# Third graph layer of a four-layer GNN: node stages five slots behind a pair's last edge, dense units from the fifth cycle on

## What was changed

The lag of the node stages goes from eight slots to five, so that no stage of the last pair but one is left for the tail. The dense units start one cycle earlier; the looped cycles stay 42, and two cycles are written out behind them, not one. In these the units reach 28 and not 14, so that the tail has 70 units and not 84. TensorE takes a unit one slot later in its cycle, and VectorE adds it up one slot later. VectorE waits for the last message sum ahead of the tail.

```diff
-LAG = CYCLE // 2
+LAG = 5
...
-DENSE_FROM = 6
+DENSE_FROM = 5
 LOOPED = (CYCLES - DENSE_FROM) // SPAN
+LAST_CYCLES = CYCLES + 1 - DENSE_FROM - LOOPED * SPAN
+LOOP_UNITS = LAST_CYCLES * UNITS
...
-TAIL_UNITS = BLOCKS - UNITS
+TAIL_UNITS = BLOCKS - LOOP_UNITS
 TAIL_STATIC = TAIL_UNITS - 6 * STRIPS
 DONE_TILE = SLOT * (CYCLE + LAG - 2)
...
             if j >= LAG:
                 node(c - 1, j - LAG)
-            elif j < NODE_STAGES - LAG:
-                node(c - 2, j + LAG)
+            elif j + CYCLE - LAG < NODE_STAGES:
+                node(c - 2, j + CYCLE - LAG)
...
-            for j in range(CYCLE):
-                slot(CYCLES, j)
-                unit(LOOPED, 0, j, 0, LOOPED)
-                node_at(node, CYCLES, j)
+            for i in range(LAST_CYCLES):
+                for j in range(CYCLE):
+                    slot(DENSE_FROM + LOOPED * SPAN + i, j)
+                    unit(LOOPED, i, j, 0, LOOPED)
+                    node_at(node, DENSE_FROM + LOOPED * SPAN + i, j)
...
         def tail_node(node, t):
-            if t < NODE_STAGES - LAG:
-                node(HALF_B - 2, t + LAG)
-            elif t < 2 * NODE_STAGES - LAG:
-                node(HALF_B - 1, t - (NODE_STAGES - LAG))
+            if t < NODE_STAGES:
+                node(HALF_B - 1, t)
...
                 def summed(g, i, j, part, first):
-                    n = j - 1
+                    n = j - 2
...
+                dve.wait_ge(S("l2_added"), 2 * EVEN)
                 for t in range(TAIL_STATIC):
                     tail_node(node, t)
                     last_unit(t, t)
...
                 def unit(g, i, j, part, first):
-                    if j < UNITS:
-                        w, group, v = unit_of(g, i, j, part)
+                    n = j - 1
+                    if 0 <= n < UNITS:
+                        w, group, v = unit_of(g, i, n, part)
...
-                        node_unit(j % 2, w, NODE["strip"][:, j % 2, :, :, :], group)
+                        node_unit(n % 2, w, NODE["strip"][:, n % 2, :, :, :], group)
```

More of the change, by code:

```diff
@@ L427, in tail_unit @@
         def tail_unit(t):
-            w, v = t + (LOOPED * BLOCKS + UNITS), t + UNITS
+            w, v = t + (LOOPED * BLOCKS + LOOP_UNITS), t + LOOP_UNITS
             if isinstance(t, int) and v < BLOCKS // 2:
                 return w, LOOPED * 2, v
-            return w, LOOPED * 2 + 1, t + (UNITS - BLOCKS // 2)
+            return w, LOOPED * 2 + 1, t + (LOOP_UNITS - BLOCKS // 2)
         def tail_node(node, t):
-            if t < NODE_STAGES - LAG:
-                node(HALF_B - 2, t + LAG)
-            elif t < 2 * NODE_STAGES - LAG:
-                node(HALF_B - 1, t - (NODE_STAGES - LAG))
+            if t < NODE_STAGES:
+                node(HALF_B - 1, t)
         def finish(sp):
@@ L695, in last_strip @@
                     elif t >= STRIPS - 2:
-                        sp.wait_ge(S("l3_unit"), LOOPED * BLOCKS + UNITS + (t - STRIPS) + 3)
+                        sp.wait_ge(S("l3_unit"), LOOPED * BLOCKS + LOOP_UNITS + (t - STRIPS) + 3)
                     load_strip(strips[k], 1, group, v).then_inc(S(f"l3_last{k}"), 16)
@@ L2505, in unit @@
                 def unit(g, i, j, part, first):
-                    if j < UNITS:
-                        w, group, v = unit_of(g, i, j, part)
-                        pe.wait_ge(S(f"l3_strip{j % 2}"), g * (8 * BLOCKS) + i * (8 * UNITS) + (j // 2 + 1) * 16)
-                        if part == 0 or (part == 1 and j < UNITS // 2):
+                    n = j - 1
+                    if 0 <= n < UNITS:
+                        w, group, v = unit_of(g, i, n, part)
+                        pe.wait_ge(S(f"l3_strip{n % 2}"), g * (8 * BLOCKS) + i * (8 * UNITS) + (n // 2 + 1) * 16)
+                        if part == 0 or (part == 1 and n < UNITS // 2):
                             pe.wait_ge(S("l3_pair"), g * SPAN + (SRC_G + 1) // 2)
@@ L2542, in _ @@
                 for t in range(TAIL_STATIC):
-                    if t == BLOCKS // 2 - UNITS:
+                    if t == BLOCKS // 2 - LOOP_UNITS:
                         pe.wait_ge(S("l3_pair"), HALF_B)
```

## What the kernel has to compute

```python
# 12,500 nodes, 64 features; 400,000 edges, sorted by destination
h = relu(layernorm(x)); x = x + L0(h, edges)          # max over edge messages
h = relu(layernorm(x)); x = x + L1(h, edges)          # two mean aggregations
h = relu(layernorm(x)); x = x + L2(h, edges, attr)    # "third layer", below
h = relu(layernorm(x)); x = x + segment_sum(h[src], dst, 12500)   # fourth layer
# L2:
m   = relu(concat[x[row], attr] @ W1 + b1) @ W2 + b2
agg = scatter_mean(m, col)
out = relu(concat[x, agg] @ W3 + b3) @ W4 + b4
```

## Where the time went without the edit

| what | value |
|---|---|
| median of 3 runs | 10024.83 us (10020.95 to 10031.43) |
| the profiled execution | 10023.46 us, span 10021.6 us |
| TensorE (PE), matmul busy | 7850.4 us, 78% |
| VectorE (DVE) busy | 6213.6 us, 62% |
| GpSimd (POOL) busy | 6085.5 us, 61% |
| ScalarE (ACT) busy | 2637.3 us, 26% |
| chain that ended last | POOL 47%, issue 24%, PE 19%, DMA 5%, DVE 4% |

### Its profile

The page is one execution under the profiler, slowest core; times in us unless marked ns, Lnnn a source line. Parts: engine busy times, 40 slices in busy tenths (PEclk is TensorE's granted clock), DMA queues, the critical chain, the costliest instruction groups (busy, mean ns, idle before and its releaser), DMA issues.

```text
span 10021.6 us, 217123 instructions
## 1 busy us (share of the span) xinstructions
PE 7850.4 (78%) x63586; PEld 6556.1 (65%) x63586; DVE 6213.6 (62%) x13048; ACT 2637.3 (26%) x6050; POOL 6085.5 (61%) x6411
## 2 busy tenths in 40 slices
PE   5666666666666666699999998888888888888888
PEld 4444444444444444499999987777777777777777
DVE  8888888888888888710022124465566565655566
ACT  2444444444444444200010001111111111111110
POOL 3777777777777777600000017777777777777773
PEclk8777777777777777799999985577778888788778
DMA  4666666666666666799999972355555555555557
GB/s 116 189 196 193 190 188 197 193 181 194 197 193 188 192 198 189 226 348 360 361 350 378 378 289 66 91 144 147 146 146 147 147 147 147 145 147 145 147 147 236
DMA packets 1111595, 1998.78 MB, mean 199 GB/s; under 512 B 424417, under 2 KB 833695, under 8 KB 1062576
## 3 DMA queue, kind: packets, MB, share of 16 engines
q1 hardware_dynamic: 879006, 1667.53, 48.8%
q0 software_dynamic: 205584, 317.44, 14.1%
q10 hardware_dynamic: 26626, 9.63, 0.4%
HBM read 1557.17 MB, written 436.69 MB: 199 GB/s over the span
## 4 chain that ended last, share of the span: by engine, by line
POOL 47%; issue 24%; PE 19%; DMA 5%; DVE 4%; POOLq 1%; DVEq 0%; ACT 0%; ACTq 0%; SPq 0%
POOL rows L758 27%; POOL rows L835 19%; PE ps L2314 15%; DMA rows<-r_table,idx 3%; POOL big L827 1%; DMA rows<-q_table,idx 1%; PE ps L2500 1%; DVE act L1714 1%; DVE big L1213 0%; DMA ring<-adjacency 0%; DVE l_part L1907 0%; PE ps L2422 0%; DVE oh_hot L1418 0%; PE ps L2478 0%; DVE oh L1299 0%
## 5 line engine op out<-in xcount | busy, mean ns | idle before, releaser
L758 POOL DMA_INDIRECT rows<-q_table,idx x3125 | 2954.6, 945 | 1012.5 <-issue 941.2
L835 POOL DMA_INDIRECT rows<-r_table,idx x3128 | 2964.7, 948 | 961.1 <-issue 916.7
L2478 PE MATMUL ps<-act,oh 128*128 128x128 f32 x6256 | 1202.5, 351 | 583.8 <-DVE big L1875 557.2
L2314 PE MATMUL ps<-big,ring 128*128 128x192 bf16 x18144 | 1582.2, 246 | 12.6 <-DMA ring<-adjacency 12.1
L2314 PEld LDWEIGHTS ps<-big,ring 128*128 128x128 bf16 x18144 | 1549.7, 98 | 22.7 <-DMA ring<-adjacency 12.8
L2478 PEld LDWEIGHTS ps<-act,oh 128*128 128x128 f32 x6256 | 1015.9, 247 | 733.0 <-DVE big L1875 655.8
L1714 DVE TENSOR_TENSOR act<-ps,rows 128x512 f32<-128x512 f32 x782 | 540.6, 691 | 1472.4 <-DMA rows<-r_table,idx 1296.9
L2192 PE MATMUL ps<-oh_hot,oh_low 128*128 128x196 bf16 x6272 | 993.4, 293 | 560.4 <-DVE oh_hot L1418 552.8
L914 ACT CAST xh<-ps 128x784 f32 (+1 forms) x1568 | 1308.6, 835 | 350.6 <-PE ps L2192 314.5
L1418 DVE TENSOR_TENSOR oh_hot<-ps,codes 128x1568 bf16<-128x1568 f32 x784 | 1381.5, 1762 | 0.0
L1029 ACT ACTIVATE act<-act 128x512 f32<-128x512 f32 x782 | 492.5, 630 | 3313.6 <-DVE act L1714 3304.6
(11 more groups left out here) (276 smaller groups left out, 7256.4 us busy)
## 6 DMA issues: line engine op xcount, KB each, us to landing
ring<-adjacency SPq DMA_DIRECT2D x202, 1792.0 KB, 8.7
big<-adjacency SPq DMA_DIRECT2D x626, 448.0 KB, 7.8
ring<-adjacency SPq DMA_DIRECT2D x188, 1344.0 KB, 8.3
adjacency<-xh SPq DMA_DIRECT2D x196, 896.0 KB
adjacency<-xh SPq DMA_DIRECT2D x196, 672.0 KB
rel_row<-edge_rel SPq DMA_DIRECT2D x391, 256.0 KB
scan_table<-big SPq DMA_DIRECT2D x391, 256.0 KB
big<-p_table SPq DMA_DIRECT2D x1564, 48.0 KB
```

The source lines that it names most:

```text
L758: nc.gpsimd.indirect_dma_start(out=rows0[:, s, k, :], out_offset=None, in_=q_table, in_offset=bass.IndirectOffsetOnAxis(idx[:, s, k:k + 1] ...
L835: nc.gpsimd.indirect_dma_start(out=rows[:, s, k, :], out_offset=None, in_=r_table, in_offset=bass.IndirectOffsetOnAxis(idx[:, s, k:k + 1], ...
L2314: ins = mm(ps[:, k // 2, 0:3 * width], RING["adj"][:, k // 2, source, :], source_pieces(source), start=source == begin, stop=source == end)
L2478: ins = mm(ps[:, 4 + s % 2, 0:HID], L2E["oh"][:, s, k, :], L2E["act"][:, s, k, :], start=k == 0, stop=k == SLOT - 1)
```

## Timing with the edit

About level: a run takes 0.14% less time than it did.

| | median (us) | runs | lowest to highest |
|---|---|---|---|
| before | 10024.81 | 38 | 10018.28 to 10031.44 |
| after | 10010.95 | 38 | 10003.00 to 10015.58 |

The ratio is 0.9986, with a 95% interval from 0.9981 to 0.9991: the kernel is 13.9 us faster, a little over 0.1% (13.6 ± 1.4 us by the means). The profiled execution took 10010.86 us, its span is 10009.0 us (10021.6 us before).

A forecast was written before the change was run, and what follows sets the result against it. GpSimd's gathers were taken to bound the loop, so the gain lies in the tail: 16.8 us for units plus 1.5 for node stages minus 2 for a later start, about 16 us less. Forecast 10008 us, range 10001 to 10016 us.

The forecast's parts named there:

- The smaller terms of the sum: In the tail: 1 to 2 us less for three node stages fewer, against a start about 2 us later.
- units cost nothing in the loop: Looped cycles: GpSimd's gathers, not TensorE, bound them, so fourteen units in one more cycle should cost nothing.
- The unit term: Tail, where strips stream from HBM: fourteen units fewer at 1.2 us a unit make 16.8 us less.
- The 1 to 2 us for the node stages: Tail's first units: they carry three node stages fewer, put at 1 to 2 us less.
- the tail starts 2 us later: End of last cycle: its final unit lies between the last two message sums, delaying last sum and first strip about 2 us.
- the last gather stays near 9886 us: End of the loop: with units free there and node-stage moves unseen, the last gather should stay near 9886 us.
- a dense cycle at half clock could overrun its 80 us: Newly dense cycle: TensorE at half clock overruns by about 23 us, giving 10032 us; given little chance.

## Afterwards

### Why the prediction was right

The time after is 10010.95 us, where 10008 us was forecast (10001 to 10016 us), and the change is under 0.2%, as was held likeliest. The main cause of the outcome is that fourteen dense units left the tail, where each costs its time, for cycles that the gathers bound, where they cost next to none. With the lag of five and the later slots of the change, but those units left in the tail, the kernel took 10028.15 us, with them moved 10010.95 us; with the units at their old slots in both kernels, the same step went from 10023.97 to 10005.83 us. By the means that is 16.5 ± 1.9 and 18.7 ± 2.3 us. The smaller terms of the sum were off, or can't be told from nothing.

**That units cost nothing in the loop, because the gathers bound it.** This held. The newly dense cycle had 71.5 us of matmul work in 80 us, where it had 62.9 us before, and took 80.4 us from its first gather to the next cycle's, against 80.0 us. The gathers' stretch, from the first to the last, grew with the fourteen units by 0.6 us from one trace to the other with the units at their old slots and by -0.4 us with them one slot later, so by nothing that can be told from chance.

**That the tail falls by 14 units at 1.2 us, 16.8 us, and by 1 to 2 us for three node stages fewer.** The tail fell by 18.0 us in the traces, from 123.3 to 105.3 us. The unit term was about right: 16.8 us lies within both intervals above. But its price was read from the tail's fastest rounds, 8.7 and 8.1 us apart. Later rounds are 9.4 to 9.7 us apart, and the two rounds that are gone took 18.2 us by the traces, 1.3 us a unit. The 1 to 2 us for the node stages are neither shown nor ruled out. With the shorter lag alone (and VectorE's wait ahead of the tail) the kernel's mean moved by 0.2 ± 2.0 us, and the tail took 122.2 us, 1.1 us less. With the later slots on both sides the shorter lag left it at 123.5 us, where it was 123.6 us.

**That the tail starts 2 us later, because a unit now stands between the last two message sums.** The mechanism was right, and the size was too high for it: from the use of the last gather's rows to the first strip it took 8.2 us with the change and 7.1 us with the last cycle's units put back to their old slots, so 1.1 us. The whole stretch, from the last gather's start, did fall by 2.0 us, from 13.2 to 11.2 us, but 0.9 us of that was the wait for the gather's rows, ahead of the sums; that it adds up to the forecast 2 us is luck. As the price of the whole shift, by which TensorE takes and VectorE adds up every unit one slot later, 2 us was too small. Taken back everywhere, it made the kernel 5.0 ± 1.8 us faster by the means, to a median of 10005.83 us. Put alone into the kernel before, it made it 3.2 ± 2.5 us slower, and put beside the lag of five, with 84 units left in the tail, 2.7 ± 2.3 us.

**That the last gather stays near 9886 us.** This step failed: it came at 9890.5 us. The gathers took 3920.0 us and not 3917.0 us. In all kernels with shifted units in the loop they took 3918.0 to 3920.4 us, in all others 3917.0 to 3918.3 us, and in each of three pairs that differ by the shift alone the shifted kernel is longer, by 1.0 to 2.7 us. The prediction asked what the units and the node stages do to the loop, and not what the shift does there. The gathers did not wait longer: GpSimd's idle time before them was 961.1 us before and 960.9 us after, while their own time rose from 2964.7 to 2967.9 us. Why units one slot later lengthen the gathers was not tried and stays open, and so does whether further traces would show the same. The rest of the 4.3 us, 1.3 us, lay before the first gather, where the change does nothing.

**That a dense cycle at half clock could overrun its 80 us and give 10032 us.** It did not come: the granted clock was 0.73 in the first dense cycle, where it was 0.50 in the cycle before the units began.

So the gain was 13.9 us and not 16 us, as far as such small differences can be told apart, because the shift by one slot, a side effect that was priced at 2 us, costs 3 to 5 us. The change would be worth about 19 us with the shift left out: that kernel took 10005.83 us, at a ratio of 0.9981 (0.9972 to 0.9990).

### What to carry to other kernels

Find the stage whose engine waits for another's fixed pace, and fill it from a stage where the same work adds up one by one: what is moved is then worth its full price in the second stage (here 1.2 to 1.3 us a unit), and the engine's busy share does not tell it. Read that price over the whole stage, not from its fastest part. What a reordering of a loop costs is to be sought at the loop's end, where the last of the work that everything waits for must not stand behind work that could wait (here about 1 us), and also within the loop, in the time of the instructions that set its pace (here 1 to 3 us). Price each side edit by a run of its own: here one line on each of two engines took back a quarter of the gain.

### What the runs showed of the hardware

A gather of 128 rows kept GpSimd for 0.944 us on the median, with 0.30 us of issue time behind it, but single ones took up to 1.4 us. These are all gathers of the layer, before and after the change; the columns are count, busy time, mean ns of one and idle time before them:

```profile
L835 POOL DMA_INDIRECT rows<-r_table,idx x3128 | 2964.7, 948 | 961.1 <-issue 916.7
```

```profile
L836 POOL DMA_INDIRECT rows<-r_table,idx x3128 | 2967.9, 949 | 960.9 <-issue 907.9
```

The idle time is the same, and the 3 us by which the gathers' stretch is longer after the change lie in the gathers' own time. So an engine that sets the pace can lose time without waiting longer for anything that the profile shows; 1 ns a gather is 3 us over 3128 gathers, as much as the side effects that this case turns on. By their single records 213 gathers before and 258 after took over 0.96 us. Of these, 46% before and 49% after overlapped the reduction of a unit on VectorE, and of the shorter ones 22% and 20%. That is a coincidence in time and no cause shown: a stretch with units is not slower as such, for the mean gather took 946 ns without units and 948 ns with them in the trace before, but 948 ns in both in the trace after. The Trainium skill ("SBUF — State Buffer", section "SBUF: two separate sides") has one cause of single long gathers: VectorE and GpSimd share a pair of ports, and while VectorE runs an operation in a two-port mode, GpSimd is locked out of the pair and can't write its descriptors. No run here shows whether that is the cause of these few ns.
